# Quartering the MLP of a fused two-layer kernel's second layer, and reordering the start of its first

**Trace summary.** How to read it: one execution, slowest core, us unless ns; L and a number is a source line. 1 busy time by engine, 2 the same in 40 slices (tenths; PEclk the granted TensorE clock), 3 DMA queues, 4 the chain that set the end, 5 groups by cost and what they waited for, 6 DMA issues and landing times.

```text
span 4173.8 us, 60958 instructions
## 1 busy us (share of the span) xinstructions
PE 3885.6 (93%) x19232; PEld 2255.6 (54%) x19232; DVE 3179.1 (76%) x6071; ACT 2596.4 (62%) x3965; POOL 2202.8 (53%) x1724
## 2 busy tenths in 40 slices
PE   7999999999999999997989999999999999999998
PEld 3656655556565655565545545455454454544544
DVE  3788999999999999999475866757658576675763
ACT  5867778787878878775345454554555545545444
POOL 3777998989899999997221313213122131221311
PEclk9999999999999999998989999998999999999999
DMA  4445554545555555544312221222112212121120
GB/s 147 127 144 162 163 166 152 163 145 159 158 162 165 164 158 164 167 151 149 109 44 61 70 55 47 78 62 68 50 55 78 61 54 61 58 78 55 55 52 19
DMA packets 250881, 442.02 MB, mean 106 GB/s; under 512 B 25844, under 2 KB 80452, under 8 KB 249668
## 3 DMA queue, kind: packets, MB, share of 16 engines
q1 hardware_dynamic: 250564, 438.14, 34.2%
HBM read 366.39 MB, written 69.21 MB: 104 GB/s over the span
## 4 chain that ended last, share of the span: by engine, by line
PE 55%; DVE 10%; ACT 7%; issue 6%; POOL 0%; DMA 0%; DVEq 0%; ACTq 0%; POOLq 0%; SPq 0%
PE ps L1390 7%; PE ps L1498 6%; PE ps L1491 6%; PE ps L1352 5%; PE ps L1371 5%; DVE ps L1874 3%; PE ps L1421 2%; PE ps L1255 2%; PE ps L1427 2%; PE ps L1303 2%; PE ps L1265 2%; PE ps L1398 2%; PE ps L1474 2%; ACT h L1515 2%; PE ps L1432 1%
## 5 line engine op out<-in xcount | busy, mean ns | idle before, releaser
L2119 POOL TENSOR_TENSOR drive<-du,b_wide 128x1024 f32<-128x1024 f32 x512 | 1202.0, 2362 | 202.9 <-DVE held L1874 124.7
L2154 POOL TENSOR_SCALAR_AFFINE_SELECT exps<-exps 128x256 f32<-128x256 f32 x512 | 216.2, 423 | 1456.4 <-ACT exps L1515 1456.3
L1515 ACT ACTIVATE exps<-ps 128x1024 f32<-128x1024 f32 (+3 forms) x768 | 620.3, 809 | 568.1 <-PE ps L1371 560.4
L1515 ACT ACTIVATE ps<-delta,neg_a 128x512 f32<-128x512 f32 x1024 | 681.7, 685 | 149.1 <-DVE heavy L1852 135.0
L1896 DVE CUSTOM_DVE_ANT_0 ps<-ps,later 128x128 f32<-128x128 f32 (+3 forms) x1024 | 483.6, 511 | 232.7 <-PE ps L1352 219.3
L1303 PE MATMUL ps<-p_all,heavy 128*128 128x128 f32 x3072 | 442.6, 279 | 75.2 <-DVE heavy L1852 68.5
L1303 PEld LDWEIGHTS ps<-p_all,heavy 128*128 128x128 f32 x3072 | 362.1, 143 | 249.9 <-DVE heavy L1852 127.3
L1852 DVE TENSOR_TENSOR heavy<-c_wide,ps 128x512 f32<-128x512 f32 x704 | 467.7, 671 | 8.1 <-issue 6.8
L1874 DVE TENSOR_TENSOR_SCAN ps<-ps,carry,drive 128x512 f32<-128x512 f32 x352 | 441.1, 1272 | 31.3 <-ACT ps L1515 31.0
L1874 DVE TENSOR_TENSOR_SCAN ps<-ps,drive 128x512 f32<-128x512 f32 x352 | 420.6, 1215 | 43.6 <-ACT ps L1515 42.2
L2105 POOL TENSOR_TENSOR held<-held,c_wide 128x1024 f32<-128x1024 f32 x160 | 377.9, 2362 | 6.4
(11 more groups left out here) (193 smaller groups left out, 6512.7 us busy)
## 6 DMA issues: line engine op xcount, KB each, us to landing
b_wide<-bc_dram SPq DMA_DIRECT2D x512, 256.0 KB, 3.4
c_wide<-bc_dram SPq DMA_DIRECT2D x512, 256.0 KB, 3.5
stacks<-parts SPq DMA_DIRECT2D x192, 256.0 KB, 2.4
qs<-stacks SPq DMA_DIRECT2D x128, 192.0 KB
ks<-stacks SPq DMA_DIRECT2D x128, 192.0 KB, 4.3
x_row<-in_x SPq DMA_DIRECT2D x14, 1024.0 KB, 7.8
resid<-mix SPq DMA_DIRECT2D x9, 1024.0 KB, 5.3
x_row<-resid SPq DMA_DIRECT2D x9, 1024.0 KB, 5.7
```

The source lines that it names most:

```text
L1515: return nc.scalar.activation(out_, in_, func, **kw)
L2119: G.tensor_tensor(drive[:, g % DRIVE_SLOTS, :, :], du[:, e, :, :], wide(b_wide[:, g % B_SLOTS, :], MD), ALU.mult).then_inc(driven, 1)
```

**Starting point.**

| What | Value |
|---|---|
| Time, median of three | 4161.8 us |
| Profiled execution, span | 4176.46 us, 4173.8 us |
| PE busy | 3885.6 us (93%) |
| PE weight load busy | 2255.6 us (54%) |
| DVE busy | 3179.1 us (76%) |
| ACT busy | 2596.4 us (62%) |
| POOL busy | 2202.8 us (53%) |
| 2100 to 4000 us: PE, DVE, ACT busy | 1805.75, 1274.39, 960.58 us of 1900 |
| the same stretch: granted TensorE clock | 0.94 of full speed |
| 0 to 95 us: PE busy, clock | 66.27 us, 0.91 |
| 150 to 2000 us: PE, DVE busy, clock | 1718.13, 1700.93 of 1850 us, 0.98 |

**Computes.**

```python
# layer 0, per sequence
xm, res = split(x @ in_proj_w.T)
xm = silu(conv(xm) + conv_b)
dt, Bm, Cm = split(xm @ x_proj_w.T)
delta = softplus(dt @ dt_proj_w.T + dt_proj_b)
h_t = exp(delta_t * A) * h_(t-1) + delta_t * B_t * xm_t
y = (C . h + xm * Dp) * silu(res) @ out_proj_w.T
...
# layer 1, per sequence
attn = softmax(mask(q @ k.T * scale)) @ v        # 16 heads of 16
...
f = gelu(x @ W1.T + b1) @ W2.T + b2              # W1 1024 x 256
```

**Patch.** In layer 1 the MLP works on quarters of a sequence (256 tokens). An f1 unit is now one quarter by two blocks of 128 hidden columns in one bank; ScalarE empties it in two instructions. h1 holds two quarters of half the tokens each, in the same memory, so that f1 of quarter q waits for o of quarter q-2. There are four Gelu calls for a sequence, not two, each over 128x2048 elements, not 128x4096. Units of f1 and o alternate in the planner's placing: f1 of quarter q+1, then o of quarter q.

In layer 0's start, two of the four gate tiles (res) of the first stretch are computed between convolution and xd; before, all four came later, within the scan. Softplus of the first stretch runs in two halves, each as soon as its two dl units are emptied; the first du and the first decays wait for the first half alone, and the second du moves behind the start of the drives. The parameters are loaded in two DMAs: those that the prelude needs first (236 of 1970 columns), the rest after the first weights and the input.

```diff
...
 FCH = 3
+QUARTER = S // 4
+NQ = S // QUARTER
+TQ = QUARTER // P
 FR = 7 * H
...
 P_AT, P_COLS = columns(PARAMS)
+P_FIRST = P_AT["fb1"][0]
...
     return ([("xt", 0, 0, k) for k in range(KD)] + [("xm", 0, m) for m in range(MI)] + [("cv", 0, m) for m in range(MI)]
-            + [("xd", 0)] + [("dl", 0, m) for m in range(MI)])
+            + [("res", 0, t) for t in range(2)] + [("xd", 0)] + [("dl", 0, m) for m in range(MI)])
...
         at = q * NS * MD
+        if q == 1:
+            add("g", ("du", j, e), 2.36, 0)
         if j:
...
         add("a", ("xt", 0, c, k), EMPTY0["xt"], 2 + k, ("p", "xt", 0, c, k))
-    for t in range(TC):
+    for t in range(2, TC):
         add("p", ("res", 0, t), LENGTH0["res"], 26 + 2 * t)
...
         spread([(kind, b, r) for kind in ("e1", "e2") for r in range(4)]
-               + [u for c in range(NC) for u in [("f1", b, c, m) for m in range(MF)] + [("o", b, c, t) for t in range(TC)]],
+               + [u for q in range(-1, NQ) for u in [("f1", b, q + 1, i) for i in range(MF // 2) if q + 1 < NQ]
+                  + [("o", b, q, t) for t in range(TQ) if q >= 0]],
                first, SPANS["mlp"])
...
         add("v", ("bias", b), 2.3, at, ("s", "resid", b))
-        for c in range(NC):
-            for m in range(MF):
-                dense(("f1", b, c, m), ("v", "e1", b, 3), ("p", "o", b, 0, TC - 1) if c else None)
-            add("a", ("gelu", b, c), 6.2, place["o", b, c, 0] - 1, ("a", "f1", b, c, MF - 1))
-            for t in range(TC):
-                dense(("o", b, c, t), ("a", "gelu", b, c), ("v", "e2", b, 3), v=[("v", "bias", b)])
+        for q in range(NQ):
+            for i in range(MF // 2):
+                dense(("f1", b, q, i), ("v", "e1", b, 3), ("p", "o", b, q - 2, TQ - 1) if q >= 2 else None)
+            add("a", ("gelu", b, q), 4.5, place["f1", b, q, MF // 2 - 1] + 2, ("a", "f1", b, q, MF // 2 - 1))
+            for t in range(TQ):
+                dense(("o", b, q, t), ("a", "gelu", b, q), ("v", "e2", b, 3), v=[("v", "bias", b)])
         for c, k in [u[2:] for u in tiles("zt", b)]:
             dense(("zt", b, c, k), ("g", "join", NG * b + NG - 1))
         for i in range(NT // 2):
-            dense(("wo", b, i), ("a", "zt", b, i // 2, KD - 1), v=[("v", "o", b, i // 2, i % 2 * 2 + 1)])
+            dense(("wo", b, i), ("a", "zt", b, i // 2, KD - 1), v=[("v", "o", b, i, TQ - 1)])
             add("s", ("store", b, i), 0.6, place["wo", b, i], ("v", "wo", b, i), late=3.0)
...
         g1, g2, h_at = place(body_at, ("g1", [P, KD, FF]), ("g2", [P, MF, D]))
-        h1, h1_end = place(h_at, ("h1", [P, MF, HALF]))
+        h1, h1_end = place(h_at, ("h1", [P, 2, MF, QUARTER]))
         assert h1_end <= late_at
...
+        def deltas_done(j, e):
+
+            return j + ND if j else e + 1
+
         def tiles_of(b, part):
...
         def _(sp):
-            sp.dma_start(p_all[:, :], p_in).then_inc(params_in, 16)
+            sp.dma_start(p_all[:, 0:P_FIRST], p_in[:, 0:P_FIRST]).then_inc(params_in, 16)
             for half, signal in ((slice(0, TC), x_first), (slice(TC, NT), x_fetched)):
                 sp.dma_start(x_row0[:, half, :], x_in[0].rearrange("(t p) d -> p t d", p=P)[:, half, :]).then_inc(signal, 16)
                 if half.start == 0:
                     sp.dma_start(w_l0[:, 0:W_AT["in"][1]], w_in[:, 0:W_AT["in"][1]]).then_inc(weights_in, 16)
+            sp.dma_start(p_all[:, P_FIRST:], p_in[:, P_FIRST:]).then_inc(params_more_in, 16)
             sp.dma_start(w_l0[:, W_AT["in"][1]:], w_in[:, W_AT["in"][1]:L0_COLS]).then_inc(weights_more_in, 16)
...
                 elif kind == "f1":
-                    c, m = unit[2:]
+                    q, i = unit[2:]
                     drained(pe, plan, ("e1", b, 3), "v")
-                    for k in range(KD):
-                        last = mm(bank, g1[:, k, m * P:(m + 1) * P], xT[b % 2][:, k, tokens(TC * c, HALF)],
-                                  start=(k == 0), stop=(k == KD - 1))
+                    for j in range(2):
+                        m = 2 * i + j
+                        for k in range(KD):
+                            last = mm(bank[:, j * QUARTER:(j + 1) * QUARTER], g1[:, k, m * P:(m + 1) * P],
+                                      xT[b % 2][:, k, tokens(TQ * q, QUARTER)], start=(k == 0), stop=(k == KD - 1),
+                                      skip_group_check=True)
                 elif kind == "o":
-                    c, tt = unit[2:]
+                    q, tt = unit[2:]
                     drained(pe, plan, ("e2", b, 3), "v")
-                    pe.wait_ge(gelu1_done, NC * b + c + 1)
+                    pe.wait_ge(gelu1_done, NQ * b + q + 1)
                     for m in range(MF):
-                        last = mm(bank[:, 0:D], h1[:, m, tt * P:(tt + 1) * P], g2[:, m, :], start=(m == 0),
+                        last = mm(bank[:, 0:D], h1[:, q % 2, m, tt * P:(tt + 1) * P], g2[:, m, :], start=(m == 0),
                                   stop=(m == MF - 1))
...
                     f(delta[j % 2][:, :, :], delta[j % 2][:, :, :], ACT.Softplus).then_inc(softplus_done, 1)
+                elif kind == "soft_pair":
+                    pair = slice(MD * task[2], MD * (task[2] + 1))
+                    drained(act, L0_PLAN, ("dl", j, pair.stop - 1), "a")
+                    f(delta[0][:, pair, :], delta[0][:, pair, :], ACT.Softplus).then_inc(softplus_done, 1)
                 elif kind == "gelu":
...
                     task_of(("silu_x", 0))
-                elif unit == ("dl", 0, MI - 1):
-                    task_of(("soft", 0))
+                elif unit[0] == "dl" and unit[2] % MD == MD - 1:
+                    task_of(("soft_pair", 0, unit[2] // MD))
             act.wait_ge(setup_a, 3)
+            act.wait_ge(params_more_in, 16)
             banks = len(DECAY_BANKS)
             def decay(k):
                 j, e, n, d = k // STEPS, k // (NS * MD) % ND, k // MD % NS, k % MD
-                act.wait_ge(softplus_done, j + 1)
+                act.wait_ge(softplus_done, deltas_done(j, e))
                 if k >= banks:
...
                 elif kind == "f1":
-                    m = task[3]
-                    f(h1[:, m, :], full(act, plan, task), ACT.Identity, bias=param("gb1")[:, m:m + 1])\
-                        .then_inc(drained_a, 1)
+                    q, bank = task[2], full(act, plan, task)
+                    for j in range(2):
+                        m = 2 * task[3] + j
+                        last = f(h1[:, q % 2, m, :], bank[:, j * QUARTER:(j + 1) * QUARTER], ACT.Identity,
+                                 bias=param("gb1")[:, m:m + 1])
+                    last.then_inc(drained_a, 1)
                 elif kind == "gelu":
-                    drained(act, plan, ("f1", n, task[2], MF - 1), "a")
-                    f(h1[:, :, :], h1[:, :, :], ACT.Gelu).then_inc(gelu1_done, 1)
+                    q = task[2]
+                    drained(act, plan, ("f1", n, q, MF // 2 - 1), "a")
+                    f(h1[:, q % 2], h1[:, q % 2], ACT.Gelu).then_inc(gelu1_done, 1)
...
-            for e in range(ND):
-                row_task(("du", 0, e))
+            row_task(("du", 0, 0))
+
             def scan_task(task):
                 if task[0] == "drive":

...
```

More of the change, by code:

```diff
@@ L46 @@
            ("g1", KD * FF), ("g2", MF * D), ("f1", KD * FF), ("f2", MF * D)]
[L47 to L50, removed]
+PARAMS = [("ident", P), ("convw", MI * NCONV), ("convb", MI), ("dtb", MI), ("alog", MI * NS), ("dskip", MI), ("ew", 2 * NT),
+          ("fb1", MF), ("qkb", 4), ("gb1", MF), ("scale", 1), ("decay", 1), ("fb2", D), ("vb", D), ("mvb", D), ("mgb", H),
+          ("mscale", H), ("outb", D), ("gb2", D), ("jdiag", 6 * H), ("mask", P), ("sumpq", FCH * H), ("mean", P)]
 def columns(layout):
@@ L421 @@
           "zt": 0.55, "wo": 1.8, "e1": 0.47, "e2": 0.47, "f1": 1.85, "o": 3.55}
-EMPTY_A = {"xt": 0.61, "qk": 0.69, "pa": 0.55, "pb": 0.24, "lt": 0.6, "jw": 0.49, "zt": 0.6, "f1": 0.69, "mt": 0.27}
+EMPTY_A = {"xt": 0.61, "qk": 0.69, "pa": 0.55, "pb": 0.24, "lt": 0.6, "jw": 0.49, "zt": 0.6, "f1": 0.8, "mt": 0.27}
 EMPTY_V = {"qk": 0.75, "pa": 0.6, "pb": 0.43, "fw": 1.42, "fr": 0.75, "ms": 0.22, "e1": 0.75, "e2": 0.75, "o": 0.42,
@@ L526, in layer1_tasks @@
         for c, k in [u[2:] for u in tiles("xt", b)]:
-            dense(("xt", b, c, k), ("v", "normal", b, 2 * c + 1), ("p", "f1", b - 2, NC - 1, MF - 1) if b > 1 else None)
+            dense(("xt", b, c, k), ("v", "normal", b, 2 * c + 1), ("p", "f1", b - 2, NQ - 1, MF // 2 - 1) if b > 1 else None)
         project(2 * b)
@@ L532, in layer1_tasks @@
                 n = NT * b + t
-                dense(("pa", b, t), ("a", "xt", b, NC - 1, KD - 1), ("p", "o", b - 1, NC - 1, TC - 1) if b else None,
+                dense(("pa", b, t), ("a", "xt", b, NC - 1, KD - 1), ("p", "o", b - 1, NQ - 1, TQ - 1) if b else None,
```

(9 more changed lines are left out.)

**Outcome.** The edit saved 1.5% of the run time.

The changed kernel takes 4098.73 us (median of four runs, 4096.4 to 4109.04 us), the kernel before 4162.41 us in the same comparison (4154.85 to 4175.83 us). The ratio is 0.9848, with a 95% interval of 0.9818 to 0.9879: 63.7 us less.

A forecast was written before the change was run, and what follows sets the result against it. The prediction took TensorE to set the pace in layer 1 and VectorE to bound layer 0's scans. 30 us of a ceiling of 80 around the Gelus plus about 9 at the start made 39 us less: 4124 us, range 4090 to 4156.

The forecast's parts named there:

- The main cause: Layer 1: TensorE loses about 5 us around each of 16 Gelus; quarters let f1 and o run during a Gelu.
- loses most: Layer 1: TensorE sets the pace and loses most around each Gelu, in idle time and granted clock.
- The term for layer 1: Layer 1's MLP in quarters: 30 us gained of a ceiling of 80 us around the Gelus.
- that discount: Layer 1: only 30 of the 80 us taken, since exps and banks still hold TensorE up in part.
- The price on ScalarE: Layer 1: 16 more Gelus and 32 more table loads, 41 us, on ScalarE, which isn't the bound.
- The start: Layer 0's start: gate tiles, Softplus by pairs and a smaller first DMA save about 9 us, kept afterwards.
- the first DMA: Start of the kernel: a smaller first parameter DMA gives 1 to 2 us.
- the gate tiles in the gap: Layer 0's start: gate tiles fill TensorE's 4.09 us wait for Silu; xd done some 2.5 us sooner.
- Softplus by pairs and the moved du: Layer 0's start: first du about 3 us sooner, second du behind the drives; first scan about 5 us sooner.
- The way to a slower kernel: Layer 1: each of 32 shorter Gelu blocks still costs TensorE some 3.3 us; about 4179 us, chance of slower 0.07.

**Why the prediction was right, and where its terms were off.**

**The main cause held.** The forecast was 39 us less; the change took 63.7 us off, inside the range but near its low end, and the part in layer 1 alone took 55 off. Layer 1's TensorE lost time around every Gelu, since only score matmuls that wait for VectorE were left to it, and quarters with two of them in h1 give it dense work there. The ten microseconds around each Gelu held 43.5 us of idle time and 26.1 us lost to the clock before, 5.2 and 1.7 us after. With quarters, but f1 of the next one made to wait for o of the last, and the two placed in turn, the kernel took 4165.1 us, against 4098.7 us with the change and 4164.1 us before: finer units and shorter Gelus gave nothing by themselves. With only that wait taken away (and the order that the planner then makes), the places still in turn, it took 4133.3 us, and TensorE's idle time in layer 1 fell from 131.2 to 100.6 us, that of the change (100.9 us). That f1 may run during a Gelu is therefore worth about 32 of the 66 us between the run in turn and the change. The forecast's words that TensorE "loses most" around each Gelu hold only for each microsecond: 82.9 of layer 1's 126.4 us of idle time before lay elsewhere.

**The term for layer 1 was mis-sized: 30 us, measured 55.** Layer 1's part alone took 4108.9 us against 4164.1. The forecast estimated a loss of 80 us around the Gelus (the stretches added up to 69.6 us) and took 30 of it, because exps and banks would still hold TensorE up. In the change only 6.9 us of those 69.6 are left, and with the Gelu's 64 table loads taken out of the changed kernel it was no faster (4108.6 us): that discount was the step that failed. The price on ScalarE, 41 us of table loads, lay beside the path, as forecast; ScalarE was busy 59.5 us longer in that stage. But the 55 us are not all the quarters'. The change also raises the planner's assumed length of emptying an f1 unit on ScalarE from 0.69 to 0.8 us, a line that the shortened diff leaves out and for which the forecast has no term. The kernel before with this length changed, and nothing else, took 4146.4 us, 18 us less; against it the quarters alone are 37.5 us faster. No run has quarters with the old length, so the share of each in the 55 us stays open.

**The forecast left out that a new order moves the clock.** The planner's order changes with any length or rule that it is given. The idle time of TensorE in layer 1 goes with the mechanism: 122 to 126 us in the three kernels with halves, 131 us with quarters in turn, 94 to 101 us in the four in which f1 may run during a Gelu. Its busy time goes with the order as well: 2021.7 us before and 2007.8 us with only the assumed length changed, for the same matmuls. With f1 free but f1 and o placed in turn the busy time was 2018.0, not 1987.3 us, and that kernel was 35 us slower than the change. How much of those 35 any good order would give, and how much interleaving as such, stays open. These busy times are of one profile each, and two profiles of one and the same order differed by 13.5 us (1987.3 and 2000.9 us), so that such a split is rough.

The rows show the clock fall where TensorE has idled between small matmuls: 0.76 over ten microseconds with 4.29 us of idle time, 1.00 in nearly all of these stretches after. The Trainium skill, "TensorE: Matmul & The Clock Gate", section "What's actually happening", says that TensorE's clock is throttled by default and that activity releases it. The trace agrees, and the filled gaps paid twice, as idle time and as clock: around the Gelus the loss by the clock fell with the idle time, and the o matmuls, which follow a Gelu, took 237.6 us in place of 257.8. They took 256.5 us in the kernel before with the new length, and 237.8 us with f1 free and placed in turn, so this part goes with the mechanism. It does not cover all of the 34.4 us by which TensorE's busy time in layer 1 is shorter.

**The start was forecast at 9 us; 6.0 came at the first scan.** Its three terms (2.5, 5 and 1 to 2 us) all lie ahead of the first scan. Of the 6.0 us 2.9 are the first DMA, which holds a part of the parameters (forecast: 1 to 2), and 2.6 the gate tiles in the gap (forecast: 2.5; the xd matmuls took 3.64 us after them, not 6.24). Softplus by pairs and the moved du, which were to give some 5 us, gave 0.5 us: this term failed. Softplus by pairs did start the first du sooner, by 2.7 us more than the steps ahead of it, as forecast. The second du stayed ahead of the drives. And GpSimd no longer bounded the first scan. Before, the scan began as its drive ended (67.60 and 67.56 us). After, its drive was done at 59.34 us, and the scan waited until 61.59 us behind a small VectorE instruction that makes ln_shift. That instruction waits for ScalarE's chain of Softplus, table load, decays, table load and square root, which ended at 59.90 us; it then took 1.52 us and ended with GpSimd's second drive.

What the start is worth over the whole kernel is less sure. The change and layer 1's part alone differ by 10 us in their medians, but their runs overlap (4096.4 to 4109.0 and 4099.8 to 4118.1 us). Layer 0's last Gelu began at 2008.2 to 2012.4 us in the five profiles with the new start, and at 2013.6, 2017.2 and 2025.8 us in the three with the old one. So the agreement of 10 us with the forecast's 9 is in part luck. The forecast's own terms, 30 and 9 us off 4161.8, give 4122.8 us, not the 4124 that it states.

**The way to a slower kernel did not come.** It needed every one of the 32 blocks to cost TensorE 3.3 us; they cost 0.2 us each (6.9 us over 32).

**What to carry to other kernels.**

Where one engine's long step stands between two stages of dense work on TensorE, cut the stages and give the buffer between them two slots, so that the next piece's first stage and the last piece's second stage can run during the step; cutting without the second slot gave nothing here. Count the gain in idle time and in clock apart: here idle time answered to the mechanism, while one changed assumption of the planner alone took 18 us off the kernel before. So give both kernels the same assumptions, and time a second order of the kernel before, before a gain of 0.4% is put down to a change. And when one chain ahead of a stage is shortened (here GpSimd's), look which other one then ends last (here ScalarE's).

**What the runs showed of the hardware.**

**A tiny VectorE instruction can wait for a whole GpSimd instruction.** Of the kernel before, VectorE and then GpSimd in the order of time (the last row is three drives merged):

```profile
1042.23 2.90 DVE L1835 SCALAR_TENSOR_TENSOR row_q<-row_q 128x1 f32<-128x1 f32 x1
1045.05 0.67 DVE L1852 TENSOR_TENSOR heavy<-c_wide,ps 128x512 f32<-128x512 f32 x1
```

```profile
1038.10 7.01 POOL L2119 TENSOR_TENSOR drive<-du,b_wide 128x1024 f32<-128x1024 f32 x3
```

A scalar_tensor_tensor on 128x1 elements, both inputs in SBUF, took 2.90 us and ended at 1045.13 us, when GpSimd's third drive ended (1045.11 us). In the profile of the kernel with the quarters alone, whose order is the same up to layer 1, it took 0.56 us:

```profile
1042.00 0.56 DVE L1846 SCALAR_TENSOR_TENSOR row_q<-row_q 128x1 f32<-128x1 f32 x1
```

In the kernel before, the granted clock was then 0.70 from 1046 to 1050 us (1.00 in the other), and the kernel stayed 4 us behind the other. The same befell at 1502.7 us, another 2.90 us. So some 8 of the 77 us between the profiled spans of the kernel before and the kernel after (4173.8 and 4096.4 us) are chance and no part of the change; the medians differ by 63.7. The Trainium skill, "SBUF — State Buffer", section "Who interferes with whom", says that a VectorE instruction with two SBUF inputs contends with a GpSimd instruction that reads SBUF, and calls the ports that the two share an exclusive lock. The trace agrees: 2.90 us for 128 elements, up to the end of the drive. It shows in both kernels just ahead of the first scan, in the instruction that makes ln_shift (1.46 us before, 1.52 us after, 0.2 us where the same instruction ran at 131.7 us of the kernel before). Before, that cost the scan nothing, as the drive that it needs ended at the same time; after, it held the scan up.

**The same order, two speeds.** The change and its twin without Gelu tables have the same order on every engine but for the loads. Layer 1 took 2088.2 us in the profile of one and 2102.1 us in that of the other, with idle times of 100.9 and 101.3 us: the 14 us are busy time of TensorE, at different granted clocks. Two such kernels 10 us apart are told from one another only by their medians over several runs, if at all.
